# Keys, queries and one weighting moved to VectorE, a tanh moved behind a gelu, and one store a block, in a gated linear attention with a mixture of experts

**Profile.** One profiled execution on the slowest core, in us unless ns is written; L12 is line 12 of the kernel. 1 busy time (PEld: TensorE's weight loads), 2 busy tenths in 40 slices (PEclk: granted clock), 3 DMA queues, 4 the chain that ended last, 5 costly groups with the idle time before them and its releaser, 6 DMA issues.

```text
span 468.2 us, 10949 instructions
## 1 busy us (share of the span) xinstructions
PE 355.1 (76%) x2909; PEld 270.7 (58%) x2909; DVE 344.5 (74%) x808; ACT 275.5 (59%) x608; POOL 307.8 (66%) x339
## 2 busy tenths in 40 slices
PE   0543255655679999999999999999999999885730
PEld 0422132222267778787878786978787878753320
DVE  7986878776767685868685868677777768585784
ACT  1583361455165859494858586766767675843361
POOL 5708787777542675848485757584857666777881
PEclk9999999669989999999999999999999999997975
DMA  5889111133220121211111121212121211012668
GB/s 139 251 243 126 52 37 52 58 111 114 76 63 19 32 58 35 53 37 48 47 45 45 45 53 35 54 36 55 35 56 31 59 35 37 18 36 76 249 167 238
DMA packets 49928, 35.79 MB, mean 76 GB/s; under 512 B 6680, under 2 KB 45344, under 8 KB 49872
## 3 DMA queue, kind: packets, MB, share of 16 engines
q1 hardware_dynamic: 44912, 24.83, 20.6%
q0 software_dynamic: 4960, 10.27, 7.2%
HBM read 16.93 MB, written 18.14 MB: 75 GB/s over the span
## 4 chain that ended last, share of the span: by engine, by line
PE 52%; POOL 7%; issue 6%; ACT 5%; DVE 1%; DMA 1%; POOLq 0%; SPq 0%; ACTq 0%; DVEq 0%
PE y_ps L1244 16%; PE state_ps L1171 9%; PE h_ps L1234 4%; PE h_ps L1236 4%; PE h_ps L1235 4%; ACT L621 3%; PE misc_ps L1270 2%; POOL kv L302 2%; PE misc_ps L1111 2%; PE misc_ps L1109 2%; PE misc_ps L1110 2%; PE turn_ps L1214 2%; PE misc_ps L1207 1%; ACT h_act L566 1%; PE misc_ps L1180 1%
## 5 line engine op out<-in xcount | busy, mean ns | idle before, releaser
L442 POOL DMA_INDIRECT mixed<-silu,slot x91 | 93.4, 1026 | 78.2 <-DVE silu L971 65.3
L1244 PE MATMUL y_ps<-w_sb,h_act 128*128 x728 | 100.3, 281 | 0.2
L1244 PEld LDWEIGHTS y_ps<-w_sb,h_act 128*128 128x128 f32 x728 | 88.6, 192 | 2.4 <-issue 1.1
L422 POOL DMA_INDIRECT slots<-row,place_u x64 | 66.2, 1035 | 30.8 <-issue 19.0
L961 DVE SCALAR_TENSOR_TENSOR mix<-y_ps,slot,ya 128x128 f32<-128x128 f32 x91 | 31.8, 349 | 62.2 <-ACT ya L571 62.1
L1234 PE MATMUL h_ps<-slot_t,w_hi 128*128 128x128 f16 x364 | 67.8, 220 | 9.3 <-ACT h_act L566 9.3
L566 ACT ACTIVATE h_act<-h_ps 128x512 f32<-128x512 f32 x91 | 54.6, 602 | 28.9 <-PE h_ps L1236 27.2
L1171 PE MATMUL state_ps<-kv,tri 128*128 128x512 f32 x120 | 65.5, 628 | 5.9 <-DVE qs L901 4.9
L506 ACT ACTIVATE proj<-misc_ps 128x448 f32<-128x448 f32 x64 | 34.7, 542 | 56.7 <-PE misc_ps L1111 56.7
L1235 PE MATMUL h_ps<-slot_t,w_hi 128*128 128x128 f16 x364 | 67.6, 220 | 0.0
L1236 PE MATMUL h_ps<-slot_t,w_lo 128*128 128x128 f16 x364 | 67.6, 219 | 0.0
(11 more groups left out here) (270 smaller groups left out, 797.4 us busy)
## 6 DMA issues: line engine op xcount, KB each, us to landing
slot<-slots SPq DMA_DIRECT2D x91, 65.5 KB, 1.9
xs<-in_L_attn_inputs_dram SPq DMA_DIRECT2D x32, 128.0 KB, 3.0
out_dram<-xs SPq DMA_DIRECT2D x32, 128.0 KB, 2.3
slots<-pad SPq DMA_DIRECT2D x55, 65.5 KB
back<-mixed SPq DMA_DIRECT2D x7, 256.0 KB, 3.8
mixed<-silu,slot POOLq DMA_INDIRECT x91, 2.3
w_raw<-in_L_ffn_w_dram SPq DMA_DIRECT2D x1, 1024.0 KB, 7.6
w_sb<-in_L_ffn_w_dram SPq DMA_DIRECT2D x2, 512.0 KB, 9.5
```

Of the source, the lines that this page charges most:

```text
L422: pool.indirect_dma_start(slots[:, :], bass.IndirectOffsetOnAxis(place_u[:, t:t + 1], 0), row[:, t, :], None).then_inc(sent[t // TILES], 16)
L442: pool.indirect_dma_start(mixed[:, :], bass.IndirectOffsetOnAxis(slot[u % RING][:, TOKEN:TOKEN + 1].bitcast(U32), 0), silu[u // 2 % SILU][ ...
L1244: m = pe.matmul(y_ps[u % 2][:, i * P:(i + 1) * P], h_act[u % 3][:, (2 * i + f) * P:(2 * i + f + 1) * P], w2_sb[f][:, bass.ds(experts[u][i] ...
```

**Old kernel.**

- median of 3 runs: 470.4 us
- profiled execution: 470.11 us
- its span: 468.2 us
- busy: TensorE, VectorE, GpSimd, ScalarE: 355.1, 344.5, 307.8, 275.5 us
- chain that ended last: TensorE, GpSimd, issue, ScalarE: 52%, 7%, 6%, 5% of the span
- mean granted clock of TensorE: 0.948
- rounds 3 to 13: 24.4 us each, 11 of them
- behind the rounds: from about 421 us to the end

**Computes.**

```python
x = inputs                                  # (32, 256, 128) fp32, 32 sequences of 256 tokens
xn = layernorm(x)
s = attn(xn)                                # gated linear attention, 16 heads, DK 4, DV 8
g = silu(moe(xn))                           # 8 experts, top 2 of a router
out = x + s * g

# attn
q, k, v = xn @ Wq, xn @ Wk * SCALE, xn @ Wv
gate = silu(xn @ Wg + bg)
log_gate = log_sigmoid(xn @ Wg1 @ Wg2) / 16
state = state * exp(log_gate) + outer(k, v)  # step by step over the 256 tokens
o = head_norm(q . state)
s = (gate * o) @ Wo

# moe
weights = softmax(top2(tokens @ router_w.T))
out = sum over the two experts of weights * (gelu(tokens @ w1[e]) @ w2[e])
```

**Patch.** Six edits.

- The weighting of the tile at place 6 in rounds 3 to 13 is done by VectorE (`weigh_own`) just ahead of its own addition. ScalarE does the other seven.
- The tanh that ScalarE did at place 6, ahead of the table load, stands at place 7, behind the eighth gelu and its weighting.
- `key_decay` and `query_decay` of blocks 14 and 15 are done by VectorE. Those of block 15 stand ahead of its third reading of block 14's state.
- `outer` waits for each state product by itself; before, the first `outer` of a block waited for all four of the last block.
- The last slot tile is sent at place 6 of round 14 instead of place 7, ahead of block 14's `outer`. Block 13's `gate_back` goes from VectorE to GpSimd, and GpSimd's first `gate_back` stands ahead of block 15's `outer`.
- `xs` holds a block's tiles in the order (sequence, half), the same order as in DRAM, so that one store takes a block of 256 KB; loads and all readers of `xs` follow by `x_at`.

```diff
-    ob = out.rearrange("(n s) (c p) d -> n c p s d", s=2, p=P)
+    ob = out.rearrange("(n s) (c p) d -> n p (s c) d", s=2, p=P)
...
+        def by_vector(step, e):
+            return e == 6 and step < FAR
...
+        def x_at(t):
+            return t - t % TILES + t % 2 * 2 + t % TILES // 2
...
-        OWN = (0, FAR - 1, FAR, FAR + 1)
+        OWN = (0, FAR, FAR + 1)
...
             def load_x(b):
                 for c in range(2):
-                    t = TILES * b + 2 * c
-                    sp.dma_start(xs[:, t:t + 2, :], xb[b, c]).then_inc(block_in[b], 16)
+                    half = xs[:, TILES * b:TILES * b + TILES, :].rearrange("p (s c) d -> p c s d", s=2)
+                    sp.dma_start(half[:, c], xb[b, c]).then_inc(block_in[b], 16)
...
             def store(b):
                 sp.wait_ge(summed, b + 1)
-                for c in range(2):
-                    t = TILES * b + 2 * c
-                    sp.dma_start(ob[b, c], xs[:, t:t + 2, :]).then_inc(stored, 16)
+                sp.dma_start(ob[b], xs[:, TILES * b:TILES * b + TILES, :]).then_inc(stored, 16)
...
         def outer(eng, b, i):
             if i == 0:
                 wait(eng, k_done, b + 1)
-                wait(eng, state_done, 4 * b)
+            wait(eng, state_done, 4 * (b - 1) + i + 1)
...
-                    u = units(k, e, -5)
-                    if u is not None:
-                        send_back(u)
+                    for u in (units(k, e, -5), units(k, 7, -5) if k == FAR and e == 6 else None):
+                        if u is not None and not (k == FAR and e == 7):
+                            send_back(u)
...
-                    if LENT <= k < blocks and e == 6:
+                    if LENT <= k < FAR and e == 6:
                         key_decay(pool, k)
                         query_decay(pool, k)
+                    if LENT <= k < blocks and e == 6:
                         outer(pool, k, 0)
...
-            pool.wait_ge(down_done, SLOTS)
-            key_decay(pool, FAR + 1)
-            query_decay(pool, FAR + 1)
+            gate_back(pool, LEFT[0], gated_pool)
             for i in range(TILES):
                 outer(pool, FAR + 1, i)
-            gate_back(pool, LEFT[0], gated_pool)
+            gate_back(pool, LEFT[1], gated_pool)
             gate_out(pool, FAR)
-            for b in LEFT[1:7]:
+            for b in LEFT[2:8]:
                 gate_back(pool, b, gated_pool)
             gate_out(pool, FAR + 1)
-            for b in LEFT[7:]:
+            for b in LEFT[8:]:
                 gate_back(pool, b, gated_pool)
...
             def weigh_first(u):
                 wait(act, down_done, u + 1)
-                wait(act, mix_done, u - 1)
+                wait(act, mix_done, u if u % UNITS == 5 else u - 1)
...
-                    u = units(k, e, -3)
-                    if u is not None and (u % 2 == 1 or u == SLOTS - 1) and e == 6:
-                        silu_tanh(u // 2)
                     if e == 6 and k < FAR:
                         act.preload_act_table_set("natural_log_exp_and_others")
-                    if units(k, e, -2) is not None:
+                    if units(k, e, -2) is not None and not by_vector(k, e):
                         weigh_first(units(k, e, -2))
-                    u = units(k, e, -3)
-                    if u is not None and (u % 2 == 1 or u == SLOTS - 1) and e != 6:
-                        silu_tanh(u // 2)
+                    for u in (units(k, 6, -3) if e == 7 else None, units(k, e, -3) if e != 6 else None):
+                        if u is not None and (u % 2 == 1 or u == SLOTS - 1):
+                            silu_tanh(u // 2)
...
+            def weigh_own(u):
+                wait(dve, down_done, u + 1)
+                wait(dve, ya_done, u)
+                dve.tensor_scalar(ya[u % 2][:, :], y_ps[u % 2][:, 0:P], slot[u % RING][:, PA:PA + 1], None,
+                                  ALU.mult).then_inc(ya_done, 1)
...
                     if units(k, e, -2) is not None:
+                        if by_vector(k, e):
+                            weigh_own(units(k, e, -2))
                         add_second(units(k, e, -2))
...
                     if k == FAR and e == 7:
                         gate_silu(k + 1)
+                        key_decay(dve, k)
+                        query_decay(dve, k)
                         log_gate(k + 1)
...
             for i in range(TILES):
+                if i == 2:
+                    dve.wait_ge(down_done, SLOTS)
+                    key_decay(dve, FAR + 1)
+                    query_decay(dve, FAR + 1)
                 read_state(FAR, i, late_state[i % 2])
```

More of the change, by code:

```diff
@@ L292, in _ @@
                     load_back(b + len(back))
-            sp.wait_ge(stored, 16 * 2 * blocks)
+            sp.wait_ge(stored, 16 * blocks)
         def outer(eng, b, i):
@@ L414, in normal @@
                 for t in range(TILES * b, TILES * b + TILES):
-                    i = pool.tensor_scalar(row[:, t, 0:P], xs[:, t, :], rstd[:, t:t + 1], shift[:, t:t + 1], ALU.mult, ALU.add)
+                    i = pool.tensor_scalar(row[:, t, 0:P], xs[:, x_at(t), :], rstd[:, t:t + 1], shift[:, t:t + 1], ALU.mult, ALU.add)
                 i.then_inc(xn_pool, 1)
@@ L486, in normal @@
                     t = TILES * b + j
-                    i = act.activation(row[:, t, 0:P], xs[:, t, :], ACT.Identity, bias=shift[:, t:t + 1], scale=rstd[:, t:t + 1])
+                    i = act.activation(row[:, t, 0:P], xs[:, x_at(t), :], ACT.Identity, bias=shift[:, t:t + 1], scale=rstd[:, t:t + 1])
                 i.then_inc(xn_done, 1)
@@ L713, in stats_of @@
                 for j in range(TILES):
-                    i = dve.bn_stats(stats[:, TILES * b + j, :], xs[:, TILES * b + j, :])
+                    i = dve.bn_stats(stats[:, TILES * b + j, :], xs[:, x_at(TILES * b + j), :])
                 i.then_inc(stats_done, 1)
@@ L943, in add_back @@
                 dve.wait_ge(x_held, b + 1)
-                dve.tensor_tensor(xs[:, TILES * b:TILES * b + TILES, :], held(b)[:, :].rearrange("p (t d) -> p t d", d=P),
-                                  back[b % len(back)], ALU.add).then_inc(summed, 1)
+                dve.tensor_tensor(xs[:, TILES * b:TILES * b + TILES, :].rearrange("p (s c) d -> p s c d", s=2),
+                                  held(b)[:, :].rearrange("p (s c d) -> p s c d", s=2, c=2),
+                                  back[b % len(back)].rearrange("p (c s) d -> p s c d", s=2), ALU.add).then_inc(summed, 1)
             def keep_slots(v):
```

**After the run.** The kernel now needs 1.5% less time.

The changed kernel takes 464.86 us (median of 6 runs, 461.9 to 465.43) against 471.33 for the kernel before, run beside it (6 runs, 470.2 to 473.41): a ratio of 0.985, with a 95% interval of 0.9826 to 0.9874. Run a second time, in another session, it took 463.27 (5 runs, 462.79 to 465.06) against 472.43, a ratio of 0.9823 (0.98 to 0.9847).

What follows compares the result with a forecast made beforehand. TensorE's queue with small gaps was taken to bound most of the kernel, SP's store queue its end. Rounds 5.5 plus tail 4.9 make 10.4 us: span 468.2 to 457.8, time 459.7 us, range 457.0 to 464.5.

Steps and rivals of the forecast that it cites:

- The rounds: Rounds 3 to 13: eighth gelu 0.57 us earlier, 0.50 kept at TensorE's state product; 11 x 0.50 = 5.5 us.
- The place of the loss: In each round VectorE's `silu`, held up by GpSimd's instructions (1.83 us against 0.42), moves only 0.5 us of the 0.57.
- Rival 2: The rounds give nothing: VectorE, with GpSimd's lock, was second bound at the state product; 465.2 us, chance 0.10.
- Block 14's and 15's keys and queries, block 13's product, VectorE's chain: Tail: block 15's exponentials 2.1 us earlier, VectorE's chain 1.45, its last sum 2.7.
- rival 3: More than the sum: the earlier tail keeps TensorE at full clock; 458.0 us, or 457.2 with 0.57 a round; chance 0.11.
- One store a block: End of program: 0.5 us an issue, SP never late, its 2.0 us go; last store lands in 2.3 plus 0.4 us.
- rival 1: Stores at the end are bound by their bytes: fourteen blocks still take 15.1 us, 2.5 saved; 462.1 us, chance 0.17.
- So the span ends with that queue and not with the arithmetic: End of program: SP's queue of 28 stores, 0.54 us each, was 2.0 us late; the arithmetic a close second.
- it lies in front of `go`, where it waited 1.9 us for `o_n` anyway: Tail: GpSimd's one additional product (1.16 us), for block 13, falls into its wait ahead of block 15's `go`.
- Within what I leave to the range: The runs' median before, 470.4 us, lies 0.3 above the profiled execution; the forecast left that difference to its range.

Runs made afterwards that it cites:

- x1: Kernel before with only the two edits of the rounds (one weighting by VectorE, the tanh behind the eighth gelu): 465.79 us, ratio 0.9873 to 0.9927.
- x4: Changed kernel with block 13's product back on VectorE: 461.76 us, ratio 0.9772 to 0.9821 against the kernel before.
- x7: Changed kernel with all five GpSimd products behind block 15's `go` (blocks 9 to 13) done by VectorE: 461.74 us, ratio 0.9777 to 0.9833 against the kernel before.
- x11: Changed kernel with 20 extra matmuls, results unread, in TensorE's idle stretches of the tail: 464.15 us, ratio 0.9808 to 0.9885 against the kernel before.
- x12: Changed kernel with block 13's product on VectorE, three GpSimd products ahead of its gates, and 20 extra unread matmuls on TensorE: 462.34 us.
- x2: Kernel before with only one 256 KB store a block and its order of tiles: 471.43 us, ratio 0.9981 to 1.0019.

**Why the prediction was right and wrong.**

*The rounds.* Right, to the numbers: 4.84 us between the gelus, a wait of 0.3 and not 0.9, rounds of 23.88 us, 0.51 kept of 0.57. From the table load near 133 us, in the round ahead of the eleven, to the last one that is 5.6 us for the 5.5; the other 0.2 of the 5.8 lie ahead of it. The place of the loss was right too: the `silu` held over two GpSimd instructions, 1.85 to 1.98 us against 0.42, in all eleven rounds. The Trainium skill, "SBUF — State Buffer", section "SBUF: two separate sides", describes a lock for a whole instruction with the loser blocked. The trace agrees on the blocking, but it lasted over the end of one GpSimd instruction and the whole of the next; blocked by the first alone, the rounds would by the prediction's estimate have kept 0.57. Rival 2 is out by x1.

*Block 14's and 15's keys and queries, block 13's product, VectorE's chain.* The mechanism was right, and the gain came out larger. Less the 5.8 us up to the last table load, block 15's exponentials are 2.8 us earlier (2.1 predicted), `go` of block 15 2.3 (1.45), VectorE's last sum 3.6 (2.7). Block 15's `k_dec` took 1.01 us and not 0.43, beside GpSimd's product at 424.65. Against that, TensorE had more clock here: 0.70 over 420 to 424 and 1.00 over 424 to 436, where it had had 0.74 over 424 to 428 and 0.50 over 428 to 432. The state product at 422.15 took 1.17 us, and its like at 429.08 had taken 2.07: rival 3 in part.

*One store a block.* SP is never late at the last sum: right. The term was mis-sized where stores follow each other: 0.86 us and not 0.5, with no pauses from 444.64 on, since then their bytes bound them, which is the mechanism of rival 1 (at a better rate than it gave: 14 blocks in 12.3 us and not 15.1). It cost nothing at the issue, since SP had caught up with VectorE by the last block, and 0.8 at the landing: 3.5 us for the last store and not 2.7. The last sum came 1.2 us earlier than forecast (453.84 against 455.0), so the stores were over at 457.4, close to the predicted end of 457.8. Two errors had cancelled in part there.

*The step that failed* is the sentence "So the span ends with that queue and not with the arithmetic". For the kernel before it was true by 0.28 us only; GpSimd's drain came next, not the arithmetic, and was missing. It moved as GpSimd's last product did, by 8.1 us, and the span gained 8.3 and not 10.4. From the prediction's own numbers (last product over at 457.1 - 5.5 = 451.6, the drain 9.16 later, 0.2 to the end) the span would have been 461.0 and the time 462.9. From this also follows that "it lies in front of `go`, where it waited 1.9 us for `o_n` anyway" was no reason to take block 13's product as free: with the same places in the queue and block 13 back on VectorE (x4), one product less stands behind `go`, and each one there moves the drain.

That rival 1 named 462.1 and the profiled execution took 461.9 is a coincidence: its bytes were real, but they were not what ended last.

*The median.* "Within what I leave to the range" was too easy. The forecast was made against one execution, and the medians lie 1.2 us (before) and 3.0 (after) above their profiled ones. The two profiles of the changed kernel differ in the clock at 80 to 160 us and in the tail; whether this makes the whole scatter, and what chooses between executions, is open. Whether the changed kernel scatters more by its nature (461.9 to 465.43 in the first session, 462.79 to 465.06 in the second) is open too.

**What to carry to other kernels.**

List for every engine when its queue is over, its closing drain included, and take the latest; where several end within a microsecond, a change to one of them is worth no more than the distance to the next until the others are moved too. Try to give the work that comes last to the engine with the short closing drain: here all products behind `go` of block 15 on VectorE (x7) gave 1.5 us by the medians, with intervals that overlap. And price a row of stores by its bytes as well as by its issues, and a sum by several executions where the granted clock differs between them.

**What the hardware showed that I had not expected.**

- GpSimd's closing drain ends 9.15 to 9.16 us behind its last product, in all 14 profiles and with 0 to 6 products behind `go`; VectorE's is over with its last sum (0.73 us, issued while that runs).
- A store's issue time on SP is 0.37 us for 256 or for 128 KB with nothing queued, and 0.86 for 256 KB while the engines are busy at 286 to 291 GB/s.
- With matmuls put into TensorE's idle stretches (x11, x12) a half-speed stretch was still there in the tail, at 420 and 432 us in x11 and from 433 us in x12.
- The last 256 KB store is over 2.3 us behind VectorE's last sum where the stores before it are 1.3 us apart (x2, x7), and 3.5 us where they come in a row (the changed kernel).
